# Second layer of a two-layer model: spikes counted by five levels, expert rows and squares added on POOL

**Profiler page.** The page is one execution under the profiler, slowest core; times in us unless marked ns, Lnnn a source line. Parts: engine busy times, 40 slices in busy tenths (PEclk is TensorE's granted clock), DMA queues, the critical chain, the costliest instruction groups (busy, mean ns, idle before and its releaser), DMA issues. The chain is left out here.

```text
span 2291.2 us, 44048 instructions
## 1 busy us (share of the span) xinstructions
PE 2020.8 (88%) x16511; PEld 1348.8 (59%) x16519; DVE 1632.5 (71%) x3673; ACT 869.7 (38%) x1694; POOL 837.0 (37%) x871
## 2 busy tenths in 40 slices
PE   3898988998998998898899899988899997889885
PEld 2574564564564565456456357666799996344443
DVE  6969669759848938947966973532367765999996
ACT  2032342233224124234123222223266554786882
POOL 2523414522632551441451353130466553221311
PEclk7998998999899889889889899899899999899997
DMA  3000000000000000000000000212422223100000
GB/s 111 11 1 15 2 2 15 13 9 15 6 17 15 1 20 16 1 20 8 9 20 2 15 10 13 93 45 111 158 72 72 71 70 91 37 23 24 5 10 14
DMA packets 70178, 72.47 MB, mean 32 GB/s; under 512 B 12976, under 2 KB 58592, under 8 KB 69840
## 3 DMA queue, kind: packets, MB, share of 16 engines
q1 hardware_dynamic: 61296, 51.75, 7.5%
q0 software_dynamic: 8672, 17.91, 2.2%
HBM read 38.05 MB, written 27.43 MB: 29 GB/s over the span
## 5 line engine op out<-in xcount | busy, mean ns | idle before, releaser
L669 ACT ACTIVATE a_prep<-ps 128x1536 f32<-128x1536 f32 (+1 forms) x112 | 155.7, 1390 | 341.7 <-PE ps L1304 210.0
L897 DVE TENSOR_REDUCE a_mpart<-ps 128x4 f32<-128x512 f32 (+1 forms) x320 | 190.7, 654 | 50.6 <-PE ps L1245 28.5
L1839 ACT ACTIVATE b_hid<-ps,b_stage 128x128 f32<-128x128 f32 x572 | 163.2, 369 | 145.1 <-PE ps L1954 140.0
L1824 POOL DMA_INDIRECT rows_y<-b_orow,b_target x143 | 164.0, 1147 | 124.9 <-DVE b_orow L1929 122.1
L482 POOL TENSOR_TENSOR a_X<-a_X,a_txy 128x480 f32<-128x480 f32 (+14 forms) x240 | 181.2, 772 | 61.3 <-DVE a_txy L847 59.9
L476 POOL TENSOR_TENSOR a_K<-a_K,a_yU 128x480 f32<-128x480 f32 (+14 forms) x120 | 83.7, 698 | 319.5 <-DVE a_yU L842 318.3
L1117 PE MATMUL ps<-a_txy,cst 128*128 128x480 f32 (+14 forms) x480 | 175.9, 472 | 10.7 <-DVE a_txy L829 10.0
L1963 PE MATMUL ps<-b_stage,b_hid 128*128 128x128 f32 x1144 | 151.5, 275 | 1.9 <-ACT b_hid L1839 1.9
L1954 PE MATMUL ps<-b_hTp,b_stage 128*128 128x128 f32 x1144 | 151.1, 275 | 0.0
L224 PE MATMUL ps<-cst 128*128 128x128 f32 x862 | 132.2, 300 | 16.2 <-issue 10.5
L864 DVE TENSOR_TENSOR a_mats<-ps,cst 128x512 f32<-128x512 f32 x112 | 69.9, 683 | 100.7 <-PE ps L1146 100.7
(11 more groups left out here) (467 smaller groups left out, 4532.3 us busy)
## 6 DMA issues: line engine op xcount, KB each, us to landing
b_hrow<-rows_h SPq DMA_DIRECT2D x143, 65.0 KB
b_w<-in_wexp SPq DMA_DIRECT2D x16, 514.0 KB
d_got<-rows_y SPq DMA_DIRECT2D x32, 256.0 KB, 3.9
rows_h<-a_txy SPq DMA_DIRECT2D x19, 325.0 KB
rows_y<-b_orow,b_target POOLq DMA_INDIRECT x143
out<-xs SPq DMA_DIRECT2D x8, 256.0 KB, 2.3
cst<-in_const SPq DMA_DIRECT2D x1, 1865.5 KB, 14.7
rows_h<-a_mats,r_slot POOLq DMA_INDIRECT x112
```

What stands on the lines that cost most here:

```text
L669: nc.scalar.activation(Pt[:, at:at + width, :], ps[:, 4:4 + width, :], ACT.Exp).then_inc(e_exp.sem, width)
L897: nc.vector.tensor_reduce(mpart[:, i, j, 4 * g:4 * g + 4], ps[:, 4 + n % 4, :].rearrange("p (r j) -> p r j", r=4)[:, :, 0:128 if i != j el ...
L1824: nc.gpsimd.indirect_dma_start(yrows, bass.IndirectOffsetOnAxis(target[:, p % DEEP:p % DEEP + 1], 0), orow[:, p % DEEP, :], None).then_inc ...
L1839: last = nc.scalar.activation(hid[:, p % 2, f, :], ps[:, p % 2, 128 * f:128 * f + 128], ACT.Gelu, bias=stage[:, p % 3, AT_B1 + f:AT_B1 + f ...
```

**Old kernel.**

- median of 3 runs: 2260.21 us (2255.91 to 2260.72)
- span of the profiled execution: 2291.2 us
- PE busy: 2020.8 us (88%)
- DVE busy: 1632.5 us (71%)
- ACT busy: 869.7 us (38%)
- POOL busy: 837.0 us (37%)

**Reference program.**

```python
    # second layer, attention part
    p_w = (p * time_w)[..., None]
    merged = jnp.concatenate([(p_w * re_m).reshape(flat), (p_w * im_m).reshape(flat), jnp.broadcast_to(p_w, (B, L, K, H, M)).reshape(flat)], axis=-1)
    cs = jnp.cumsum(merged, axis=1)
    num_re, num_im, den = jnp.split(cs, 3, axis=-1)
    inv_den = 1.0 / jnp.maximum(den, 0.0001)
    re = (num_re * inv_den).reshape(B, L, K, H * M)
    im = (num_im * inv_den).reshape(B, L, K, H * M)
    mean_sq = (jnp.sum(jnp.square(re), -1) + jnp.sum(jnp.square(im), -1)) / (2.0 * H * M)
    rsq = jax.lax.rsqrt(mean_sq[..., None] + 1e-05)
    ...
    y = re_n @ W_re + im_n @ W_im
    return y * x_gate @ W_out

    # second layer, feed-forward part
    h = jnp.square(jax.nn.relu(jnp.einsum('bsd,fd->bsf', x, W_fc)))
    y = jnp.einsum('bsf,df->bsd', h, W_proj)
    def step(mem, _):
        reset = spike_fn(mem - THRESHOLD)            # 1.0 where the argument is above 0
        mem_new = BETA * mem + y - reset * THRESHOLD   # BETA 0.9, THRESHOLD 1.0
        spk = spike_fn(mem_new - THRESHOLD)
        return (mem_new, spk)
    _, spks = jax.lax.scan(step, jnp.zeros_like(y), None, length=5)
    return jnp.sum(spks, axis=0) / 5

    # the whole
    x = x + ga * L0_attn(layernorm(x) * (1 + ca) + sa)
    x = x + gb * L0_ffn(layernorm(x) * (1 + cb) + sb)   # top 4 of 16 experts
    x = x + ga * L1_attn(layernorm(x) * (1 + ca) + sa)
    x = x + gb * L1_ffn(layernorm(x) * (1 + cb) + sb)   # gates of layer 1
```

**Modification.** Three pieces of layer 1 are changed, and the order table with them.

- Spikes: the number of spikes in five steps is a function of y alone. Five levels are found by bisection when the program is built, for each n the largest y that gives fewer than n spikes, and the count is the number of levels that y exceeds. The 13 DVE operations of a sample (4 `c_pot`, 4 `c_neg`, 5 `c_cnt`) become five `c_cnt` operations on `c_yn`.
- Gather: for samples 1 to 7 the two additions of the expert rows (128x1024, then 128x512) are POOL's; DVE keeps the product with the gate and the addition to `xs`.
- Squares: POOL adds two neighbouring slots of `c_nsq` into one of two slots of `c_npair`, and PE sums four pairs in the bank SUM where it summed eight squares.
- ORDER_C has new strings for all four engines, with a stream g for POOL.

In the diff the strings of PE, DVE and ACT are left out.

```diff
--- before.py
+++ after.py
@@ -196,24 +196,24 @@
 
 
 ORDER_C = {
...
-    'po': ('fffkkmmfffmmfffmmfffmmssfffmmssfffmmssfffmmssfffmmssssssss'),
...
+    'po': ('ggggfffmgkgmffgmmfkmmfmmffmmmmggffgmfmgmsmmfmfmfgsmsmfgmsfmgfmmmmsffsfmmmmmmsfsffmmssmmmmmssssss'),
 }
 
 
-def each(stream, n=B):
-
-    for b in range(n):
+def each(stream, samples=range(B)):
+
+    for b in samples:
         yield from stream(b)
         yield
 
@@ -2007,6 +2007,30 @@
 MAGIC = 1.5 * 2.0 ** 23
 TURN = 6.283185
 STEPS, DECAY, THRESHOLD = 5, 0.9, 1.0
+
+
+def spikes_of(y):
+
+    potential, count = 0.0, 0
+    for _ in range(STEPS):
+        potential = DECAY * potential + y - (THRESHOLD if potential > THRESHOLD else 0.0)
+        count += potential > THRESHOLD
+    return count
+
+
+def spike_levels():
+
+    levels = []
+    for n in range(1, STEPS + 1):
+        low, high = 0.0, 2.0 * THRESHOLD
+        while (low + high) / 2 not in (low, high):
+            middle = (low + high) / 2
+            low, high = (low, middle) if spikes_of(middle) >= n else (middle, high)
+        levels.append(low)
+    return levels
+
+
+LEVELS = spike_levels()
 FOLD = 12
 
 
@@ -2041,17 +2065,17 @@
         r1, fabs = frac, phase
         eg, sig, gate = sb("eg", [128, T]), sb("sig", [128, T]), sb("gate", [128, 2, T])
         sn, prod, num = sb("sn", [128, 2 * M, T]), sb("prod", [128, 2, T]), sb("num", [128, 2 * M, T])
-        nsq = sb("nsq", [128, M, T])
+        nsq, npair = sb("nsq", [128, M, T]), sb("npair", [128, 2, T])
         den, denm, dsq = sb("den", [128, T]), sb("denm", [128, T]), sb("dsq", [128, T])
         lr, rs, yg, yT = sb("lr", [128, T]), sb("rs", [128, T]), sb("yg", [128, T]), sb("yT", [128, T])
         hid, yn = sb("hid", [128, NF, T]), sb("yn", [128, T])
-        pot, neg, cnt, ya = sb("pot", [128, T]), sb("neg", [128, T]), sb("cnt", [128, T]), sb("ya", [128, T])
+        cnt, ya = sb("cnt", [128, T]), sb("ya", [128, T])
 
         got = ahead.got
         raw, sign = (sn[:, i:i + 4, :].rearrange("p (g h) (b d) -> p g (h b) d", g=2, d=D) for i in (0, 4))
         s_gates = once(nc, "c_gates", 3)
         e_got, s_wz = ahead.e_got, ahead.s_wz
-        e_comb, e_in = ev("comb", 3), ev("in")
+        e_comb, e_gated, e_in = ev("comb", 2), ev("gated"), ev("in")
         s_der, s_soft, s_time = once(nc, "c_der", 6), once(nc, "c_soft", 5), once(nc, "c_time")
         e_stats, e_mv, e_lnv, e_rstd, e_xn, e_xT, e_hT = (ev(x, n) for x, n in (
             ("stats", NT), ("mv", NT), ("lnv", 1), ("rstd", 1), ("xn", NT), ("xT", 1), ("hT", 1)))
@@ -2063,10 +2087,11 @@
         e_ph, e_frac, e_abs, e_sin = ev("ph", M), ev("frac", M), ev("abs", M), ev("sin", 2 * M)
         e_eg, e_lg, e_sig, e_gate = ev("eg"), ev("lg"), ev("sig"), ev("gate")
         e_prod, e_num, e_nsq = ev("prod", 2 * M), ev("num", 2 * M), ev("nsq", 2 * M)
-        e_den, e_denm, e_dsq, e_mix, e_sum = ev("den"), ev("denm"), ev("dsq"), ev("mix", 2 * M), ev("sum", 2 * M + 1)
+        e_pair = ev("pair", M)
+        e_den, e_denm, e_dsq, e_mix, e_sum = ev("den"), ev("denm"), ev("dsq"), ev("mix", 2 * M), ev("sum", M + 1)
         e_lr, e_rs, e_yg, e_yT, e_o, e_x = ev("lr"), ev("rs"), ev("yg"), ev("yT"), ev("o"), ev("x")
         e_h, e_rel, e_hid, e_f, e_yn = ev("h", NF), ev("rel", NF), ev("hid", NF), ev("f"), ev("yn")
-        e_spk, e_pot, e_neg, e_ya, e_end = ev("spk", STEPS), ev("pot", STEPS - 1), ev("neg", STEPS - 1), ev("ya"), ev("end")
+        e_spk, e_ya, e_end = ev("spk", STEPS), ev("ya"), ev("end")
         stored = G.stored
         block = ctx.enter_context(nc.Block())
 
@@ -2118,7 +2143,15 @@
                 if b:
                     po.wait_ge(*e_dsq(b - 1))
                 nc.gpsimd.tensor_scalar(denm[:, :], den[:, :], 1e-4, None, ALU.max).then_inc(e_denm.sem, 1)
-                yield
+                for k in range(M):
+                    yield
+                    po.wait_ge(*e_nsq(b, 2 * k + 1))
+                    if k >= 2:
+                        po.wait_ge(*e_sum(b, k - 2))
+                    elif b:
+                        po.wait_ge(*e_sum(b - 1, k + 2))
+                    two = 2 * (k % 2)
+                    nc.gpsimd.tensor_tensor(npair[:, k % 2, :], nsq[:, two, :], nsq[:, two + 1, :], ALU.add).then_inc(e_pair.sem, 1)
 
             def spikes(b):
                 xb = xs[:, b * NT:b * NT + NT, :]
@@ -2133,7 +2166,16 @@
                 po.wait_ge(*e_ya(b))
                 nc.gpsimd.tensor_tensor(xb, xb, tokens(ya[:, :]), ALU.add).then_inc(e_end.sem, 1)
 
-            weave(ORDER_C["po"], k=scaled(), f=each(front), m=each(middle), s=each(spikes))
+            def gather(b):
+                rows = got[:, b % 2, :, :, :]
+                po.wait_ge(*e_comb(b - 1))
+                po.wait_ge(*e_got[b % 2](b // 2))
+                nc.gpsimd.tensor_tensor(rows[:, 0:2, :, :], rows[:, 0:2, :, :], rows[:, 2:4, :, :], ALU.add).then_inc(e_comb.sem, 1)
+                yield
+                po.wait_ge(*e_comb(b, 0))
+                nc.gpsimd.tensor_tensor(rows[:, 0, :, :], rows[:, 0, :, :], rows[:, 1, :, :], ALU.add).then_inc(e_comb.sem, 1)
+
+            weave(ORDER_C["po"], k=scaled(), g=each(gather, range(1, B)), f=each(front), m=each(middle), s=each(spikes))
 
         @block.scalar
         def _(act):
@@ -2235,9 +2277,9 @@
                     yield
                     act.wait_ge(*e_num(b, n))
                     if n >= M:
-                        act.wait_ge(*e_sum(b, n - M))
+                        act.wait_ge(*e_pair(b, (n - M) // 2))
                     elif b:
-                        act.wait_ge(*e_sum(b - 1, n + M))
+                        act.wait_ge(*e_pair(b - 1, (n + M) // 2))
                     nc.scalar.activation(nsq[:, n % M, :], num[:, n, :], ACT.Square).then_inc(e_nsq.sem, 1)
 
             def back(b):
@@ -2277,7 +2319,7 @@
                 yield
                 act.wait_ge(*e_f(b))
                 if b:
-                    act.wait_ge(*e_pot(b - 1))
+                    act.wait_ge(*e_spk(b - 1))
                 nc.scalar.activation(yn[:, :], ps[:, EVEN, :], ACT.Copy, scale=-1.0).then_inc(e_yn.sem, 1)
 
             weave(ORDER_C["act"], f=each(front), m=each(middle), b=each(back))
@@ -2312,17 +2354,18 @@
 
             def gather(b):
                 rows = got[:, b % 2, :, :, :]
-                ve.wait_ge(*e_got[b % 2](b // 2))
-                nc.vector.tensor_tensor(rows[:, 0:2, :, :], rows[:, 0:2, :, :], rows[:, 2:4, :, :], ALU.add).then_inc(e_comb.sem, 1)
-                yield
-                ve.wait_ge(*e_comb(b, 0))
-                nc.vector.tensor_tensor(rows[:, 0, :, :], rows[:, 0, :, :], rows[:, 1, :, :], ALU.add).then_inc(e_comb.sem, 1)
-                yield
-                ve.wait_ge(*e_comb(b, 1))
+                if b == 0:
+                    ve.wait_ge(*e_got[0](0))
+                    nc.vector.tensor_tensor(rows[:, 0:2, :, :], rows[:, 0:2, :, :], rows[:, 2:4, :, :], ALU.add).then_inc(e_comb.sem, 1)
+                    yield
+                    ve.wait_ge(*e_comb(0, 0))
+                    nc.vector.tensor_tensor(rows[:, 0, :, :], rows[:, 0, :, :], rows[:, 1, :, :], ALU.add).then_inc(e_comb.sem, 1)
+                    yield
+                ve.wait_ge(*e_comb(b))
                 nc.vector.tensor_tensor(rows[:, 0, :, :], rows[:, 0, :, :], wts["gate1"][:, b:b + 1, :].broadcast_to([128, NT, D]),
-                                        ALU.mult).then_inc(e_comb.sem, 1)
-                yield
-                ve.wait_ge(*e_comb(b))
+                                        ALU.mult).then_inc(e_gated.sem, 1)
+                yield
+                ve.wait_ge(*e_gated(b))
                 xb = xs[:, b * NT:b * NT + NT, :]
                 nc.vector.tensor_tensor(xb, xb, rows[:, 0, :, :], ALU.add).then_inc(e_in.sem, 1)
 
@@ -2424,28 +2467,12 @@
             def spikes(b):
                 ve.wait_ge(*e_yn(b))
                 if b:
-                    ve.wait_ge(*e_neg(b - 1))
-                    ve.wait_ge(*e_spk(b - 1))
-                nc.vector.scalar_tensor_tensor(pot[:, :], yn[:, :], DECAY, yn[:, :], ALU.mult, ALU.add).then_inc(e_pot.sem, 1)
-                yield
-                ve.wait_ge(*e_yn(b))
-                if b:
                     ve.wait_ge(*e_ya(b - 1))
-                nc.vector.tensor_scalar(cnt[:, :], yn[:, :], -THRESHOLD, None, ALU.is_lt).then_inc(e_spk.sem, 1)
-                for s in range(STEPS - 1):
-                    yield
-                    ve.wait_ge(*e_pot(b, s))
-                    if s:
-                        ve.wait_ge(*e_spk(b, s))
-                    nc.vector.scalar_tensor_tensor(neg[:, :], (neg if s else yn)[:, :], -THRESHOLD, pot[:, :], ALU.is_lt,
-                                                   ALU.add).then_inc(e_neg.sem, 1)
-                    yield
-                    ve.wait_ge(*e_neg(b, s))
-                    if s < STEPS - 2:
-                        nc.vector.scalar_tensor_tensor(pot[:, :], neg[:, :], DECAY, yn[:, :], ALU.mult,
```

(48 more changed lines are left out.)

**Effect.** The edit hardly moved the run time (-0.32%).

The changed kernel takes 2250.6 us (median of 11 runs, 2248.58 to 2257.42), the kernel before 2257.1 us (median of its 11 runs, 2251.9 to 2263.21). The ratio is 0.9968, with a 95% interval of 0.9953 to 0.9982: about 7 us faster, not 42.

What follows compares the result with a forecast made beforehand. The prediction took DVE to set the pace before the change, with three engines within 8 us of each other after it. About 37 us over seven samples plus about 5 us at the end gave 42 us less: 2218 us, range 2200 to 2240.

Steps and rivals of the forecast that it cites:

- Which engine set the pace: Last stage, 2057.3 to 2182.6 us: DVE, busy 122.7 of 125.3 us, sets the pace.
- that DVE's load falls by what is taken off it: Last stage: 48.4 us of spikes and 14.9 us of gathers leave DVE, which falls from 306.2 to about 243 us.
- The load of POOL itself: Last stage: 32 additions, some 48 us, and gathers, about 30 us, bring POOL to near 150 us, far from full.
- the stretched POOL operation: c_denm on POOL, stretched to 2 us, named beside the new POOL work in the case for a slower kernel.
- The pace of three samples: Samples in the last stage: 41.8 us each becomes about 35.5 to 36.5, about 37 us saved over seven.
- letting the busiest engine work 90% of the time: Last stage: three engines within 8 us of each other; busiest at 90% gives 35.5 to 36.5 us a sample.
- The end of the last sample: Last sample's spikes, 2277 to 2285.8 us: five DVE operations in place of 13 save about 5 us.
- The strongest way to slower: Squares through ACT, POOL, PE hold ACT and PE back over 8 us a sample: about 2272 us; slower, chance 0.04.

**Why the prediction was wrong.**

Layer 1 is here the stretch from the start of the experts' last `b_hid` to the end of the kernel, and a time of it is from one traced execution.

**Which engine set the pace was read rightly, with a limit.** Before the change DVE was busy 332.8 of layer 1's 384.8 us. Time added to DVE came out one for one: in the kernel with the five levels alone, 32 POOL additions that nobody waited for added 21.0 us of DVE time and 22.1 us of time. Time taken off DVE came out only by half, as said below.

**The step that failed: that DVE's load falls by what is taken off it.** The prediction took 63 us from DVE and moved about 80 us of additions to POOL, asking only whether POOL had room. The trace shows 65.3 us taken off (48.4 us of `c_pot` and `c_neg`, 16.9 us of gathers) and DVE's busy time lower by only 11.0 us, so the operations that stayed grew by 54.3 us. The groups that grew most: the cumulative sums `c_num` by 14.6 us, their inputs `c_prod` 10.2, `c_frac` 6.9, `c_cnt` 6.7, `c_poly` 3.5, `c_xn` 3.5, `c_den` 2.4, `c_sn` 2.0. After the change 28 of the 64 `c_prod` overlapped a POOL operation; 18 of them took 1.0 us or more, 14 of these 1.7, in place of 0.68, and none of the other 36 did. The load of POOL itself was foreseen nearly right: 32 additions of 1.4 to 1.6 us (they took 1.67) and 30 us of gathers (31.2). DVE's idle time rose by 2.8 us only, from 52.0 to 54.8, so neither new waits nor a lower TensorE clock (0.91 of full speed before, 0.90 after, in the mean) can be more than a small part.

**This is the main cause of the small gain: POOL's new additions held DVE's operations up.** With the five levels alone, and nothing new on POOL, the kernel took 2236.7 us, 22 to 24 us less than before; 32 POOL additions to a tile that nobody reads brought it back to 2258.0 us. In the changed kernel itself, narrowing POOL's additions of squares to one column (which leaves the sums of squares out) gave 2230.8 us, 20 us less, with every wait in place. With the gathers back on DVE it took 2244.9 us, 6 us less, a difference at the edge of what these runs can tell. With squares and gathers both undone under the new order strings it took 2235.8 us. So the spikes gain over 20 us, and the two moves to POOL lose 15 of them.

**What of POOL's work does it.** 30.7 us of fills, which read nothing, in the same places of POOL's order cost DVE 3.4 us where 39.7 us of additions cost 21.0. A `c_cnt` that overlapped such additions and nothing else of POOL's took 1.49 us in the mean, one that overlapped such fills 0.70; for `c_prod` it was 1.34 and 0.67. And DVE's `c_yg` and `c_gate`, which read one tensor from PSUM, kept 674 and 732 ns in the changed kernel, though 5 and 2 of their 8 overlapped a POOL operation. The Trainium skill, "SBUF — State Buffer", section "SBUF: two separate sides", states the rule: a shared port pair is an exclusive lock between a GpSimd operation and a DVE operation in a 2-port mode, or a DVE operation with two SBUF inputs against a GpSimd one that reads SBUF, and the loser blocks. With that rule the trace and the fills agree: 1.7 us in place of 0.68, no growth with a PSUM input, and under the fills only `c_xn`, with one tensor input, clearly grew (4.6 us). That `c_xn` runs in a 2-port mode no run here shows.

**The price was in the profile before.** There, too, `c_prod` had a mean of 783 ns while most of them took 0.67 us. Of the 14 that overlapped a POOL operation 7 took 1.03 to 1.76 us; none of the 50 others took over 0.7. `c_denm` on POOL had a mean of 2089 ns against 1.5 us at its shortest. The prediction saw the stretched POOL operation and used it only as a cost to POOL.

**The pace of three samples was carried too far.** The prediction set out from 41.8 us a sample, read where three samples pass, and took a gain of 5 to 6 us for each of seven. From the first `c_yn` to the last the kernel before needed 250.5 us, 35.8 us a sample: the seven distances were 36.0, 41.5, 41.3, 42.6, 37.6, 22.9 and 28.6 us. After the change they were 42.8, 42.8, 44.3, 34.4, 36.0, 23.4 and 21.7 us, 245.4 in all, so the first three were not shorter but longer. That is 5.1 us less in sum, where the prediction had about 37. With the levels alone it was 234.4 us.

**Half of DVE's saving does not reach the end even without POOL.** With the levels alone DVE was busy 42.0 us less and layer 1 was 22.4 us shorter; DVE's idle time grew from 52.0 to 71.6 us, in waits for ACT's `c_yn` (14.4 to 20.4 us), ACT's `c_sn` (2.7 to 8.7) and others. The prediction allowed for such waits by letting the busiest engine work 90% of the time; DVE's share in that kernel was 80%.

**The end of the last sample was right.** The prediction took about 5 us off it, since five operations stand there in place of 13. From the start of the last `c_yn` to the end it was 14.8 us before and is 9.4 us after, 5.4 us less. It is two thirds of all that the change gained in layer 1. The head, up to the first `c_yn`, grew from 119.5 to 121.7 us.

**The strongest way to slower missed as a mechanism.** It put the danger in the longer way of a square, in the waits of ACT and PE for POOL's pairs. PE waited for them 6.3 us in the whole of layer 1. POOL's additions without any reader cost as much (21 us) as the additions of squares did (20 us, by the narrow ones). How much of the 20 us that narrow additions gave back came from a shorter hop, and not from less stretch, stays open: DVE's busy time fell by 29.1 us in that run, more than the time did.

**What to carry to other kernels.**

When DVE sets the pace, moving an elementwise operation with both inputs in SBUF from DVE to POOL can be no gain: here each addition of 128x512 on POOL took 0.66 us from DVE, what it would have taken there. Before counting POOL's idle time as room, compare the shortest and the mean duration of DVE's own operations in the stretch, and see whether the long ones overlap POOL's work: that difference is what POOL already costs. Taking work away paid (eight DVE operations a sample fewer: over 20 us). In a joint change, measure each part alone: here one part gained more than the whole.

**What the runs showed of the hardware.**

That the stretch is over half as long as the work put on POOL was unexpected: 32 additions of 1.24 us on POOL added 21.0 us to DVE's busy time. It comes in steps: of the 64 `c_prod` of the changed kernel 45 took about 0.68 us, three 1.03 and 14 about 1.7, with one at 0.73 and one at 2.16. Fills on POOL cost DVE a ninth of their own time (3.4 of 30.7 us), additions half of theirs (21.0 of 39.7 us), and a one-input `c_xn` was held up as much by the fills as by the additions (640 and 641 ns in the mean in the first norm of a sample, 383 with neither).
